# Skewed copies of a bias table: four heads in the head projection, twelve in the head attention

### What does this kernel compute?

```python
x = x + 0.5 * _L0_ffn_ref(_layernorm(x), ...)
x = x + _L0_attn_ref(_layernorm(x), ...)          # 16 heads, x is 2 x 2048 x 256
x = x + 0.5 * _L0_ffn_ref(_layernorm(x), ...)

# inside _L0_attn_ref
q = x @ Wq.T + bq; k = x @ Wk.T + bk; v = x @ Wv.T + bv
qm = q.reshape(d_batch * NB_HEADS, q_len, d_head)     # km, vm alike
att = jnp.einsum('nqd,nkd->nqk', qm, km)
att = jax.nn.softmax(att, axis=-1)
rel_pos = jnp.arange(q_len)[:, None] - jnp.arange(q_len)[None, :]
single = rel_bias[_relative_position_bucket(rel_pos)]
batch_pos = jnp.transpose(jnp.tile(single, (1, 1, d_batch)), (2, 0, 1))
att_out = jnp.einsum('nqk,nkd->nqd', att + batch_pos, vm)
```

### What was edited?

Only the heads 0 to 3 are copied in the head projection. The heads 4 to 15 are copied inside the head attention: after the loads of head h, in every second block, SyncE issues the copy of head h + 1, and before it loads a head from 4 on it waits for that head's copy.

```diff
--- before.py
+++ after.py
@@ -879,6 +879,9 @@
                     probabilities(i + 1)
 
 
+SKEWED = 4
+
+
 def head_project(nc, tag, x_in, w, y_d, parts_d, v_d, table_d, skew_d, finished):
 
     with ExitStack() as ctx:
@@ -944,7 +947,7 @@
                 sp.wait_ge(table_step, 2)
                 sp.dma_start(table_d, table[:, :]).then_inc(table_moved, 16)
                 sp.wait_ge(table_moved, 16)
-                for h in range(HEADS):
+                for h in range(SKEWED):
                     sp.dma_start(skew_d[h], table_d[h:h + 1, :].broadcast_to([P, TABLE])).then_inc(table_moved, 16)
 
             load_x(0)
@@ -968,7 +971,7 @@
             for u in range(2):
                 sp.wait_ge(y_stored[u], 16 * TILES // 2)
                 sp.wait_ge(v_stored[u], 16 * TILES // 2)
-            sp.wait_ge(table_moved, 16 * (HEADS + 1))
+            sp.wait_ge(table_moved, 16 * (SKEWED + 1))
 
         @block.gpsimd
         def _(pool):
@@ -1142,7 +1145,7 @@
                     token_rows(t, half)
 
 
-def head_attend(nc, tag, parts_d, v_d, skew_d, pos_d, att_d):
+def head_attend(nc, tag, parts_d, v_d, table_d, skew_d, pos_d, att_d):
 
 
 
@@ -1234,6 +1237,7 @@
         def rows_in(dram, h, b):
             return rows(dram, 2 * h + b).rearrange("t (c d) -> (t c) d", d=DH).rearrange("(g p) d -> p g d", p=P)
 
+        skewed = sem("skewed")
         block = ctx.enter_context(nc.Block())
 
         @block.sync
@@ -1255,8 +1259,13 @@
                         sp.dma_start(qs[row:row + 1, n % SLOTS, :, i * COLS:(i + 1) * COLS].bitcast(F32),
                                      mT[at:at + RC, :]).then_inc(m_loaded, 16)
 
+            def skew(h):
+                sp.dma_start(skew_d[h], table_d[h:h + 1, :].broadcast_to([P, TABLE])).then_inc(skewed, 16)
+
             def load_head(h):
                 k = h % SLOTS
+                if h >= SKEWED:
+                    sp.wait_ge(skewed, 16 * (h - SKEWED + 1))
                 flat = skew_d[h].rearrange("k j -> (k j)")
                 band_rows = flat[P - 1:P - 1 + P * (TABLE - 1)].rearrange("(k j) -> k j", j=TABLE - 1)[:, 0:3 * P]
                 sp.dma_start(band[:, k].rearrange("p a b -> p (a b)"), band_rows).then_inc(head_loaded[k], 16)
@@ -1291,6 +1300,8 @@
                     load_qk(n + 2, LOW, score_loaded)
                 if n % 2 == 0 and n // 2 + SLOTS < HEADS:
                     load_head(n // 2 + SLOTS)
+                    if n // 2 + SLOTS + 1 < HEADS:
+                        skew(n // 2 + SLOTS + 1)
                 if n // 2 + 1 < HEADS:
                     store_pos(n // 2 + 1, n % 2)
                 if n + 1 < BLOCKS:
@@ -1872,7 +1883,7 @@
 
         feed_forward(1, x, x1)
         head_project(nc, "hp", x1, w, y_d, parts_d, vh_d, table_d, skew_d, shared.values())
-        head_attend(nc, "ha", parts_d, vh_d, skew_d, pos_d, att_d)
+        head_attend(nc, "ha", parts_d, vh_d, table_d, skew_d, pos_d, att_d)
         head_close(nc, "hc", w, att_d, y_d, x1, x2)
         feed_forward(2, x2, out)
```

### Where does the old version spend its time?

How to read it: one execution, slowest core, us unless ns; L and a number is a source line. 1 busy time by engine, 2 the same in 40 slices (tenths; PEclk the granted TensorE clock), 3 DMA queues, 4 the chain that set the end, 5 groups by cost and what they waited for, 6 DMA issues and landing times. The chain is left out here.

```text
span 3188.9 us, 55346 instructions
## 1 busy us (share of the span) xinstructions
PE 2893.7 (91%) x20714; PEld 1758.8 (55%) x20714; DVE 2123.8 (67%) x3332; ACT 1796.8 (56%) x3503; POOL 770.4 (24%) x1336
## 2 busy tenths in 40 slices
PE   5788999997799999999999999999785589899999
PEld 2576888885533333333333333333253267688888
DVE  4445555444679999999999999999144444555554
ACT  3345333334227888888888888888633244433333
POOL 2642310001322222222222222211112354230000
PEclk7899999998759999999999999999988699999999
DMA  7695211006944444554554445442043488321110
GB/s 221 227 284 178 67 40 31 30 24 208 278 57 57 51 54 53 62 62 60 62 62 54 54 54 62 54 53 33 19 143 115 126 277 280 119 67 31 30 31 20
DMA packets 446942, 302.05 MB, mean 95 GB/s; under 512 B 170307, under 2 KB 421287, under 8 KB 446679
## 3 DMA queue, kind: packets, MB, share of 16 engines
q1 hardware_dynamic: 412758, 214.59, 33.8%
q0 software_dynamic: 33920, 83.93, 8.5%
HBM read 183.27 MB, written 118.78 MB: 95 GB/s over the span
## 5 line engine op out<-in xcount | busy, mean ns | idle before, releaser
L1482 DVE TENSOR_REDUCE mx_ha<-s_ps_ha 128x2 f32<-128x1024 f32 x1024 | 1242.6, 1221 | 112.8 <-PE s_ps_ha L1389 108.3
L1547 ACT ACTIVATE probs_ha<-s_ps_ha 128x512 f32<-128x512 f32 x2048 | 1108.5, 595 | 224.7 <-PE s_ps_ha L1400 91.9
L1389 PE MATMUL s_ps_ha<-ks_ha,qs_ha 48*128 48x512 f32 x2048 | 765.0, 457 | 21.2 <-DMA ks_ha<-parts_d 15.8
L1400 PE MATMUL s_ps_ha<-qs_ha,ks_ha 50*128 50x512 f32 x2048 | 754.3, 448 | 0.9 <-ACT probs_ha L1547 0.2
L1411 PE MATMUL o_ps_ha<-probs_ha,vs_ha 128*32 128x256 f32 (+1 forms) x7936 | 653.0, 401 | 21.4 <-DVE oT_ha L1509 21.4
L1389 PEld LDWEIGHTS s_ps_ha<-ks_ha,qs_ha 48*128 48x128 f32 x2048 | 316.6, 192 | 457.7 <-DVE mx_ha L1482 357.9
L859 ACT ACTIVATE probsT_a<-pT_ps_a 128x512 fp32r<-128x512 f32 x256 | 146.4, 597 | 423.7 <-PE pT_ps_a L733 423.7
L1411 PEld LDWEIGHTS o_ps_ha<-probs_ha,vs_ha 128*32 128x32 f32 x7936 | 157.5, 108 | 382.6 <-issue 181.8
L1400 PEld LDWEIGHTS s_ps_ha<-qs_ha,ks_ha 50*128 50x128 f32 x2048 | 308.5, 187 | 32.7 <-ACT probs_ha L1547 32.2
L1340 POOL TENSOR_TENSOR onorm_ha<-oT_ha,rinv_ha 128x256 f32<-128x256 f32 x32 | 19.9, 622 | 1016.2 <-DVE rinv_ha L1512 1016.2
L776 DVE TENSOR_REDUCE nmax_a<-s_ps_a 128x1 f32<-128x2048 f32 x64 | 146.7, 2292 | 162.2 <-PE s_ps_a L722 162.2
(11 more groups left out here) (202 smaller groups left out, 3875.6 us busy)
## 6 DMA issues: line engine op xcount, KB each, us to landing
xs_p<-xs_d SPq DMA_DIRECT2D x282, 128.0 KB
ys_d<-y_p SPq DMA_DIRECT2D x66, 512.0 KB, 3.6
qs_ha<-parts_d SPq DMA_DIRECT2D x192, 128.0 KB, 6.3
ks_ha<-parts_d SPq DMA_DIRECT2D x192, 128.0 KB, 7.2
parts_d<-parts_hp POOLq DMA_DIRECT2D x32, 512.0 KB, 5.1
leaf_w_p<-in_wa SPq DMA_DIRECT2D x6, 1048.0 KB
leaf_w_p<-in_wb SPq DMA_DIRECT2D x6, 1040.0 KB
xs_d<-y_p SPq DMA_DIRECT2D x6, 1024.0 KB, 12.3
```

The source lines that it names most:

```text
L1389: nc.tensor.matmul(s1_ps[:, e % BANKS, :], qs[0:QKROWS, n % SLOTS, c, :], ks[0:QKROWS, n % SLOTS, g * 4:(g + 1) * 4, :].rearrange("p c t - ...
L1400: nc.tensor.matmul(out, ks[LOW:LOW + KR, n % SLOTS, c, :], qs[LOW:LOW + KR, n % SLOTS, g * 4:(g + 1) * 4, :].rearrange("p c t -> p (c t)") ...
L1482: nc.vector.reduce_max(mx[:, at:at + 2], s1_ps[:, e % BANKS:e % BANKS + 2, :], AX_X).then_inc(s1_free, 1)
L1547: nc.scalar.activation(probs[:, (n + c) % (LATE + 1), g * 512:(g + 1) * 512], s2_ps[:, turn % TURNS, :], ACT.Exp).then_inc(s2_free, 1)
```

### How fast was the old version?

| what | value |
|---|---|
| median of three runs | 3185.46 us (3180.98 to 3193.54) |
| the profiled execution | 3190.76 us, span 3188.9 us |
| mean granted TensorE clock | 0.942 of full speed |
| PE busy | 2893.7 us (91%) |
| VectorE (DVE) busy | 2123.8 us (67%) |
| ScalarE (ACT) busy | 1796.8 us (56%) |
| GpSimd (POOL) busy | 770.4 us (24%) |
| DMA | 302.05 MB, mean 95 GB/s |

### What was expected?

In the head projection, full transfer engines and VectorE's wait for a value store were taken as the bounds; 10 us, between 8.7 and 11.3, came off 3185.5 us, attention charged 0, giving 3175.5: predicted 3175 us, range 3162 to 3189.

### Faster or slower?

New time over old: 0.9973, so close to no change.

| | before | after |
|---|---|---|
| median of ten runs | 3184.73 us (3177.85 to 3197.17) | 3180.22 us (3172.05 to 3185.04) |
| ratio of the times | | 0.9973, 95% interval 0.9960 to 0.9986 |
| the profiled execution's span | 3188.9 us | 3177.5 us |
| mean granted TensorE clock | 0.942 | 0.943 |
| PE busy | 2893.7 us | 2889.1 us |

A forecast was written before the change was run, and what follows sets the result against it.

The forecast's parts named there:

- the byte rate: Head projection: transfer engines stay full until the stage ends, so 3.15 MB fewer at 363 GB/s gain 8.7 us.
- the term by the wait: Head projection: VectorE's wait for its value buffer falls from 17 to about 5.5 us, a gain of 11.3 us.
- The wait left over: Head projection: the first value tile's store lands near 790.6 us, leaving VectorE about 5.5 us of wait.
- The strongest way to the other side: Head attention: copies queued ahead of position stores and maxima rows delay blocks 2 us each; 24 us return, time 3199 us.
- The transfer time in the prediction: Head attention: twelve copies add about 0.8 us of transfer each, 8.7 us in all, hidden and charged 0.

The follow-up runs named there:

- run 27: No single run: the unchanged kernel before, executed 27 times more beside the experiments; six at mean clock 0.942 took 3186.80 to 3190.00 us.

### Why was the prediction right, and which terms were off?

**What bounds the stage.** The prediction said that the transfer engines are full from the burst of copies to the end of the head projection, and that one wait of VectorE, 16.96 us for the buffer of a value tile whose store stood behind sixteen copies on SyncE's queue, stops all engines. That held: no engine was busy from 790 to 800 us, TensorE waited 13.1 us, and the transfer engines were busy for 98% of the time or more from 780 to 840 us. With one, four, eight and sixteen copies ahead of the store the projection took 97.91, 100.80, 103.08 and 110.19 us for 30.91, 31.70, 32.74 and 34.84 MB, which is 314 to 318 GB/s each time. The main cause of the gain is this: twelve copies of 0.262 MB, 3.15 MB in all, left a stage whose transfer engines were full, and all twelve had stood ahead of the store that VectorE waited for. The stage became 9.39 us shorter (110.19 to 100.80 us), 0.78 us a copy on the mean. The program is faster by 8.6 us (ratio 0.9973, interval 0.9960 to 0.9986, which is 4.5 to 12.7 us).

**The sum.** The prediction took 10 us, between 8.7 us by the byte rate and 11.3 us by the wait. Measured, both ends of it are seen: TensorE finished 14.59 us sooner, VectorE, the last of the engines, 12.25 us sooner, and the stores then needed 8.32 us instead of 5.46 us to land, so 2.86 us went back and 9.39 us stayed. The byte rate was the nearer of the two. What it lacked is the last 0.7 us: per copy the rate of 363 GB/s of a full stretch gives 0.72 us, and the stage paid 0.78 us. That 10 us came so near is in part luck: it was a choice between two bounds without a reason for the place between them, the term by the wait was 3.4 us too small, and the drain of the stores, which took some of it back, was not in the sum.

**The wait left over.** The prediction had the store land near 790.6 us and 5.5 us of the wait left. The wait ended at 786.95 us and was 2.26 us long, so it fell by 14.7 us and not by 11.3 us. From 775.5 to 787 us SyncE's queue moved 1.80 MB, and the prediction had counted 2.47 MB ahead of the landing; its 5.62 MB held also what SyncE issues behind the store, in the kernel before a y store at 789.96 us and a load of x at 793.54 us. But five more of 1.7 to 3.0 us followed in the later tiles, 12.8 us in all, which the sum did not foresee. The first five cost nothing, as TensorE was busy for 10.00 of each 10 us from 780 to 830 us: it finished 89.4 us after the start of the stage, as it did with one copy, where VectorE never waited. The last, of 3.01 us, came after TensorE's end, and VectorE finished 2.4 us later than with one copy. A total of waits on VectorE says nothing of their price while TensorE is full.

**Bytes or order.** The prediction left open which of the two it was. With all sixteen copies kept in the projection, but four at a time behind the value stores, and the first value store also ahead of the table's, the stage took 107.04 us. So a third of the gain, 3.15 of 9.39 us, was had by the order, with no byte moved elsewhere. The other 6.24 us came only with the bytes gone; no other order was tried.

**The attention.** It was charged nothing, and from its second block on it cost nothing: a block takes 42.53 us with a copy in every second block, as it did without, and with the copies left out (heads 4 to 15 reading the tables of heads 0 to 3) 28 blocks took 1191.4 us against 1190.9 us with them. The strongest way to the other side, 2 us for each copy through the queue that also carries position stores and maxima rows, did not come about. The prediction had each copy issued two heads before it is read. It is one head: the copy for head 4 is issued at 925.16 us and loaded from at 1009.94 us, the next at 1020.13 and 1095.01 us. The margin of 75 to 85 us was enough. The transfer time in the prediction, 8.7 us in all, is 0.72 us a copy and not 0.8 us; nothing was added up from it.

**Against the Trainium skill.** The page "DMA: Bandwidth & Descriptors", section "Issuing engines are not separate DMA queues", says that transfers started by different engines share the same 16 DMA engines and interleave. The traces agree: in the projection only the transfers that SyncE issues were changed, and the stores issued by GpSimd (`parts_d`) went from 5.1 to 8.2 us to landing in the median. The same page, section "Where 436 GB/s comes from", gives about 358 GB/s as the limit between HBM and SBUF. Full stretches of 10 us ran here at 352 to 391 GB/s before and after the change, and at 401 GB/s in one with the sixteen copies spread. So the measurement lies above the figure in places, and the measurement decides here.

**What the two profiles alone would have misled about.** Their spans differ by 11.4 us, and at block 1 of the attention by 15.6 us, more than the stage gave. The surplus at block 1 goes with the time at which TensorE's clock returned, as the last section shows. It lasted through the attention (15.7 us at the first load behind it, 2307.27 and 2291.59 us), and 4.3 us of it were gone at the end.

### What carries over to other kernels?

In a stage whose transfer engines are full to its end, count the bytes. A transfer moved into a stage that has room for it gave back about its bytes at the rate of a full stretch, here 0.78 us for each 0.262 MB, and part of what the engines gained beyond that was taken back while the stores drained. A burst of transfers that nobody needs yet should not be issued ahead of a store that frees a buffer; putting it behind was worth 3.15 us here with no byte moved elsewhere. Before a wait is priced, look whether TensorE is idle in it: of six waits of 12.8 us in all only the last cost anything, 2.4 us, and the one wait of 16.96 us before held TensorE up for 13.1 us.

### What did the runs show of the hardware?

The granted clock at the head of the attention moved single traces by nearly as much as the change did. After the projection, where TensorE stood idle between the two stages, its clock is at 0.50 of full speed, that is 1.2 of 2.4 GHz. Apart from a few microseconds near 880 to 890 us it stays there, and it returns to 1.00 about 959.5 us in the kernel before and about 935 us in the changed one; with eight copies it was about 923 us (each worked out from the granted clock of a stretch of 4 us). Busy time by stretch, before, after, and with eight copies (PE busy second; the granted clock is third from the end):

```profile
920.00:940.00 20.00, 19.65 (x86) 7.40 (x86) 15.12 (x13) 10.76 (x20) 0.00 (x0) 0.50 0.95 103
940.00:960.00 20.00, 20.00 (x105) 7.92 (x104) 9.81 (x9) 8.68 (x16) 0.00 (x0) 0.51 0.00 1
960.00:980.00 20.00, 20.00 (x195) 7.38 (x193) 18.73 (x20) 17.18 (x33) 0.00 (x0) 1.00 0.15 24
```

```profile
920.00:940.00 20.00, 20.00 (x132) 6.96 (x124) 13.16 (x12) 11.44 (x23) 0.00 (x0) 0.62 0.47 60
940.00:960.00 20.00, 20.00 (x190) 8.43 (x182) 17.74 (x19) 16.16 (x31) 0.00 (x0) 1.00 0.07 9
```

```profile
920.00:940.00 20.00, 19.99 (x166) 7.84 (x167) 18.06 (x15) 15.71 (x30) 0.00 (x0) 0.93 0.54 59
```

TensorE is as busy at the low level as at the high one; with 20.00 us busy it starts 105 matmuls at the one and 190 to 195 at the other, so it is the limit there. From the first to the second load of maxima rows it took 55.6 us in the kernel before, 48.7 us in the changed one and 43.1 us with eight copies, in the order of the clock's return. This put the changed kernel 15.6 us ahead at block 1 in its trace; at the end of the span 11.4 us were left. Whole times go with the mean clock too: of the ten runs of the changed kernel the fastest, 3172.05 us, had a mean clock of 0.946, and the three slowest, 3182.84 to 3185.04 us, had 0.942.

So it helps to compare executions of one mean clock. The kernel before was run 27 times more beside the experiments. At 0.942 six of these took 3186.80 to 3190.00 us and three of the changed kernel 3182.84 to 3185.04 us; at 0.944 six took 3181.93 to 3186.73 us and three 3174.23 to 3181.16 us. From 0.942 to 0.946 the means at one clock lie 4.5 to 8.2 us apart. The change is a gain at every one of these clocks, and perhaps a smaller one than the 9.39 us of the projection in single traces; where the rest goes is not shown.

Whether the change itself makes the clock return sooner is open. In all five traces of changed kernels it came at 923 to 941 us, in the one trace of before at 959.5 us. But the mean clock over whole executions is nearly the same, 0.9430 in the 27 of before and 0.9435 in the ten of the changed kernel, so whole executions do not show a lead as large as the one in the traces.
